# A two-layer transformer block on one core: 61 and 64 rows for the score matmuls, and the job slots written out

## The chip, the cores and the metric

One core of a Trainium2 chip runs the whole program. The metric is the device time of one execution in microseconds (us). Before the change the median of three runs is 736.52 us (735.36 to 746.31).

## The reference

The input x is 16 sequences of 256 tokens with 128 features. Layer A is causal attention with 16 heads of 8 features, then a residual and a normalisation:

```python
scores = jnp.einsum('bhqd,bhkd->bhqk', q, k) / jnp.sqrt(jnp.float32(HD))
scores = jnp.where(causal, -jnp.inf, scores)
attn = jax.nn.softmax(scores, axis=-1)
ctx = jnp.einsum('bhqk,bhkd->bhqd', attn, v)
x = _layernorm(x + ctx @ Wo + bo)
```

Layer B normalises its input with a gain and a shift, does full attention (no mask, with biases) in the same shapes, adds the residual, normalises again, and sends each token to the one of 8 experts with the largest gate logit (128 to 512 features, relu, 512 to 128). A residual and a last normalisation end it. The outputs are float32.

## The kernel before, in words

There are 32 jobs: jobs 0 to 15 are the sequences of layer A ("layer 0" in the code), jobs 16 to 31 those of layer B ("layer 1"). After them the experts run, over 39 tiles of 128 tokens that were gathered by expert.

**Scores with float32 precision from bf16.** q and k are split into three bf16 parts each (`first_qk`, `rest_qk`, `second_qk`, `third_qk`). The parts go to DRAM (`store_parts`) and come back (`load_ops`) so that six pairs of parts with 8 features lie below each other: 48 rows (`PAIR_ROWS`) of `q_ops` and `k_ops`. Eight heads lie in partitions 0 to 63, the other eight in partitions 64 to 127; each half is a row group of 64 rows (`ROWS_G`), and 48 of them hold parts. One matmul over 48 rows gives the scores of a head.

**The maximum first.** The scores are computed twice. The first time (`max_matmul`, L493, for layer 0 with mask matmuls at L500 that add -3e38 with 64 rows of `causal_g` and `shifted_b`), VectorE takes the negative row maximum (`reduce_unit`, L958). GpSimd splits it into three bf16 parts (`split_max`), TensorE turns it (`turn_max`), ScalarE copies it (`copy_max`), and SyncE's DMA puts it as three more rows (48 to 50) under the 48 (`load_max`). `k_ops` is filled with ones once, by GpSimd (L1414), so that the three rows of `k_ops` opposite the maximum are ones; the rows above them keep ones too and are not read. The second time (`exp_matmul`, L531, 51 rows, `M_ROWS`), the matmul gives scores minus maximum, transposed, and ScalarE writes the exponentials to `probs` (`exp_unit`, L793). In layer 0 GpSimd sets the masked half to zero (`mask_unit`, L1285). `probs_v` (L562) multiplies with v.

**Slots.** The engines run the same order, written by hand. In the slot of job n each engine does, by halves of the heads and units of 512 columns, the exponentials of job n, the maxima of jobs n+1 and n+2, the output and the residual of job n-1, and the input projections of job n+4. There are 6 units a half in layer 0 and 8 in layer 1. The two score matmuls of a unit are issued in turn, one in each half of the array. Waits are semaphore counts. `run_slots` issues slots -4 to 33: slots 4 to 11 are a loop of two passes with four slots a pass, slots 20 to 27 another; the others are straight code. In a loop the count is computed from the loop register, and `hold`, the wait of VectorE, GpSimd and SyncE in most steps, adds a semaphore increment behind a wait with such a count.

**Start.** SyncE issues the inputs and weights. GpSimd makes constants (22 steps, `CONST_STEPS`), VectorE zeroes `v_aug` and sets its ones. `load_ops` of the first four jobs waits for GpSimd's constants, later ones for the job's predecessor in the buffer (`AHEAD` = 4 buffers).

Of the kernel before, what the change touches and what calls it, by code (L numbers as in the profile page):

```python
# [28 lines left out]
U32 = mybir.dt.uint32  # L29
# [5 lines left out]
P = 128  # L35
# [4 lines left out]
JOBS = 2 * B  # L40
# [2 lines left out]
TOK = B * S  # L43
TERMS = 3
PAIR_ROWS = 6 * HD
M_ROWS = PAIR_ROWS + TERMS
LOAD_DMAS = 3
ROWS_G = P // 2
AHEAD = 4
# [16 lines left out]
def layer_of(job):  # L66
    return 0 if job < B else 1


def unit_base(job, layer):  # L70

    return job * (2 * UNITS[0]) if layer == 0 else job * (2 * UNITS[1]) - B * 2 * (UNITS[1] - UNITS[0])


def run_slots(eng, slot):

    for n in range(-AHEAD, 4):
        slot(n // 2, n % 2, n)
    with eng.Fori(1, 3) as i:
        for r in range(4):  # L80
            slot(2 * i + r // 2, r % 2, 4 + r)
    for n in range(12, 20):
        slot(n // 2, n % 2, n)
    with eng.Fori(5, 7) as i:
        for r in range(4):
            slot(2 * i + r // 2, r % 2, 20 + r)
    for n in range(28, 34):
        slot(n // 2, n % 2, n)


# [14 lines left out]
def hold(eng, sem, value):  # L105


    eng.wait_ge(sem, value)
    if not isinstance(value, int):
        eng.sem_inc(HOLDS[eng.engine], 1)  # L110
# [6 lines left out]
def seq_postln_kernel(nc, x, Wq, Wk, Wv, Wo, bo, ln1_g, ln1_b, ln2_g, ln2_b, wq, bq, wk, bk, wv, bv,  # L117
                      wo, bo1, gate_w, gate_b, w1, b1, w2, b2, out):
    with ExitStack() as ctx:
        def sb(name, shape, dt=F32):  # L120
            return ctx.enter_context(nc.sbuf_tensor(name, shape, dt))
# [4 lines left out]
        def sem(name):  # L126
            return ctx.enter_context(nc.semaphore(name))
# [42 lines left out]
        q_ops, k_ops = qk_ops[:, :, 0], qk_ops[:, :, 1]  # L170
# [30 lines left out]
        at = sb("at", [P, BLK, E])  # L201
# [51 lines left out]
        zeros_ready = sem("zeros_ready")  # L253
# [94 lines left out]
        def _(sp):  # L348
# [32 lines left out]
            def load_ops(i, par, n, d, hf):  # L381

                k, g, p = n + d, i + (par + d) // 2, (par + d) % 2
                if hf == 0:
                    hold(sp, parts_out[p], 16 * (g + 1))
                if k >= AHEAD:

                    hold(sp, exp_scored, unit_base(2 * i + par + d - AHEAD, layer_of(k - AHEAD)) + (hf + 1) * UNITS[layer_of(k - AHEAD)])
                else:
                    hold(sp, consts_ready, CONST_STEPS)  # L390

                heads = slice(hf * HH, (hf + 1) * HH)
                to = hf * ROWS_G
                for n_parts in (3, 2, 1):

                    src = parts_dram[p].rearrange("s d h t -> (s d) h t")
                    n_rows, apart = n_parts * HD, (2 * TERMS - n_parts) * HD
                    pair = bass.AP(src.tensor, src[0:1, heads].offset, [[H * S, n_rows], [apart * H * S, 2], [1, HH * S]])
                    sp.dma_start(qk_ops[to:to + n_rows, k % AHEAD].rearrange("p t h s -> p t (h s)"),
                                 pair).then_inc(ops_in[2 * p + hf], 16)  # L400
                    to += n_rows

            def load_max(i, par, n, d, hf):

                k, p = n + d, (par + d) % 2
                at = hf * ROWS_G + PAIR_ROWS
                hold(sp, m_rows_ready, 2 * (2 * i + par + d) + hf + 1)
                sp.dma_start(qk_ops[at:at + TERMS, k % AHEAD, 0].rearrange("s h t -> s (h t)"),
                             m_rows[:, hf]).then_inc(m_in[2 * p + hf], 16)
# [43 lines left out]
                if is_job(n + 1):  # L453
                    load_max(i, par, n, 1, 1)

            run_slots(sp, slot)


        @block.tensor
        def _(pe):  # L460
# [19 lines left out]
            def max_matmul(i, par, n, hf, u, a):  # L480

                d, of = max_half(hf)
                l, r = layer_of(n + d), (n + d) % AHEAD
                n_parts = max_parts(l, u)
                bank = ps_max[u % 2]
                at = of * ROWS_G
                if l == 1 or u < 4:
                    blk, nh, nk = (u // 4 if l == 1 else 1), 2, S
                else:
                    blk, nh, nk = 0, 4, P  # L490
                if a < nh:
                    h = (2 * (u % 4) if nh == 2 else 4 * (u - 4)) + a
                    last = nc.tensor.matmul(bank[:, a * nk:(a + 1) * nk], q_ops[at:at + PAIR_ROWS, r, h, blk * P:(blk + 1) * P],  # L493
                                            k_ops[at:at + PAIR_ROWS, r, h, 0:nk], start=(a == 0), stop=(a == n_parts - 1),
                                            skip_group_check=True)
                else:
                    lo = a - nh
                    cols = bank[:].rearrange("p (a s) -> p a s", a=nh)[:, :, nk - P + lo * ROWS_G:nk]
                    mask = causal_g[at:at + ROWS_G, 0:P - lo * ROWS_G].unsqueeze(1).to_broadcast([ROWS_G, nh, P - lo * ROWS_G])
                    last = nc.tensor.matmul(cols, shifted_b[at:at + ROWS_G, (1 - lo) * ROWS_G:(1 - lo) * ROWS_G + P], mask,  # L500
                                            start=False, stop=(a == n_parts - 1), skip_group_check=True)
                if a == n_parts - 1:
                    last.then_inc(max_scored, 1)
# [13 lines left out]
            def exp_matmul(i, par, n, hf, u, w):  # L517

                l, r = layer_of(n), n % AHEAD
                nw = exp_parts(l, u)  # L520
                bank = ps_exp[u % 2]
                at, end = hf * ROWS_G, hf * ROWS_G + M_ROWS
                if l == 1:
                    a, kb, w0, q0 = u // 4, u // 2 % 2, 2 * (u % 2), 0
                elif u % 3 < 2:
                    a, kb, w0, q0 = u // 3, 0, 2 * (u % 3), 0
                else:
                    a, kb, w0, q0 = u // 3, 1, 0, P
                nq = S - q0
                h = 2 * (w0 + w) + a  # L530
                last = nc.tensor.matmul(bank[:, w * nq:(w + 1) * nq], k_ops[at:end, r, h, kb * P:(kb + 1) * P],  # L531
                                        q_ops[at:end, r, h, q0:S], start=(w == 0), stop=(w == nw - 1),
                                        skip_group_check=True)
                if w == nw - 1:
                    last.then_inc(exp_scored, 1)
# [193 lines left out]
                step(i, par, n, 0)  # L729
                step(i, par, n, 1)  # L730

            run_slots(pe, slot)
            rank((JOBS + 2) // 2, 0, JOBS + 2)


# [49 lines left out]
        def _(act):  # L785
# [111 lines left out]
                step(i, par, n, 0)  # L897
                step(i, par, n, 1)

            run_slots(act, slot)  # L900


            pad_regions(act, range(1, E, 2))
# [36 lines left out]
        def _(dve):  # L940
# [184 lines left out]
            for a in range(2):  # L1125
                ins = nc.vector.memset(v_aug[:, :, :, a:H:2, 16 * a + HD:16 * a + HD + 1].rearrange("p j b h c -> p (j b) h c"), 1.0)
            ins.then_inc(zeros_ready, 1)

            def step(i, par, n, hf):

# [39 lines left out]
                step(i, par, n, 0)  # L1170
                step(i, par, n, 1)

            run_slots(dve, slot)
            for t in range(3):
                place((JOBS + 2) // 2, 0, JOBS + 2, t)

# [97 lines left out]
        def _(pool):  # L1274
# [182 lines left out]
                step(i, par, n, 0)  # L1457
                step(i, par, n, 1)

            run_slots(pool, slot)  # L1460
            hold(pool, row_tails, B)
            hold(pool, rows_ready, B)
            scatter_rows((JOBS + 2) // 2, 0, JOBS + 2)
# [82 lines left out]
```

## Time and profile before

| | |
|---|---|
| median of 3 runs (lowest, highest) | 736.52 us (735.36, 746.31) |
| the profiled execution, its own time | 741.66 us |
| its span in the profile | 739.5 us |
| TensorE busy | 617.1 us, 83% |
| VectorE, ScalarE, GpSimd busy | 65%, 56%, 59% |
| mean granted clock of TensorE | 0.900 |

How to read it: busy time is a share of the span; the granted clock is 1.00 at 2.4 GHz and 0.50 at 1.2 GHz, and a value between them is a mean over a stretch with both. "Issue" is idle time for which the profile shows no releaser. A group of instructions is named by its line, its engine and its tiles. PE is TensorE's matmul, PEld its weight load, DVE VectorE, ACT ScalarE, POOL GpSimd, SP SyncE.

### The profile page before, as it was taken

Reading aid. Unit: us, or ns where it says so; the run is one execution under the profiler, and the core shown is the slowest. Engines: PE = TensorE matmul, PEld = TensorE weight load, DVE = VectorE, ACT = ScalarE, POOL = GpSimd, SP = SyncE. Lnnn points to the kernel's source line nnn. Section 1 sums busy time; section 2 is a strip of 40 time slices with the busy share of each in tenths; the row PEclk is TensorE's granted clock in tenths of the full one; section 3 lists DMA queues with packets and bytes.
Section 4 is the critical chain, followed back from the end, with each engine's and each line's share of the span. In section 5 each row is a group of like instructions: output and inputs, shape, how many; then the busy total and the mean of one; then the engine's idle time right before and its main releaser. Section 6 shows DMA issues by size and latency. Waiting matters only on the chain.

```text
span 739.5 us, 20931 instructions
## 1 busy us (share of the span) xinstructions
PE 617.1 (83%) x6008; PEld 355.4 (48%) x6009; DVE 478.8 (65%) x1364; ACT 415.6 (56%) x974; POOL 437.5 (59%) x958
## 2 busy tenths in 40 slices
PE   2699999986989999897788888888888885399993
PEld 1354555553555555443333343344443343299992
DVE  1354777775577766767777777667767844367773
ACT  2124666564365654456666666666656663177772
POOL 6123777774577766643566565556554665257774
PEclk9999999999799987669988988889888998599997
DMA  4635576554255443444343443334333210423320
GB/s 119 113 78 132 142 188 136 116 113 95 60 112 118 88 88 88 87 88 89 81 95 82 78 93 87 94 88 96 84 83 81 49 46 16 139 86 93 89 72 14
DMA packets 76620, 68.35 MB, mean 92 GB/s; under 512 B 10724, under 2 KB 67703, under 8 KB 76544
## 3 DMA queue, kind: packets, MB, share of 16 engines
q1 hardware_dynamic: 67632, 55.79, 35.0%
q0 software_dynamic: 2960, 6.91, 2.5%
q10 hardware_dynamic: 5952, 4.73, 2.4%
q8 instruction: 36, 0.59, 0.3%
q14 instruction: 40, 0.33, 0.2%
HBM read 44.36 MB, written 22.71 MB: 91 GB/s over the span
## 4 chain that ended last, share of the span: by engine, by line
PE 70%; DVE 9%; issue 8%; ACT 5%; POOL 4%; DMA 2%; SPq 1%; DVEq 0%; POOLq 0%; ACTq 0%
PE ps_acc L562 15%; PE ps_max L493 15%; PE ps_max L500 5%; DVE negmax L958 5%; PE ps_x L610 5%; PE ps_mv L583 4%; PE ps_max L755 4%; PE ps_acc L620 4%; PE ps_acc L634 3%; PE ps_acc L767 3%; PE ps_exp L531 2%; PE ps_acc L627 2%; PE ps_mv L767 2%; PE ps_exp L755 2%; PE ps_x L602 2%
## 5 line engine op out<-in xcount | busy, mean ns | idle before, releaser
L958 DVE TENSOR_REDUCE negmax<-ps_max 128x2 f32<-128x512 f32 (+1 forms) x448 | 303.0, 684 | 165.8 <-PE ps_max L493 83.6
L793 ACT ACTIVATE probs<-ps_exp 128x512 f32<-128x512 f32 x448 | 259.2, 595 | 120.2 <-PE ps_exp L531 114.8
L493 PE MATMUL ps_max<-qk_ops 48*128 48x256 bf16 (+1 forms) x1024 | 188.9, 285 | 64.1 <-DVE negmax L958 37.6
L531 PE MATMUL ps_exp<-qk_ops 51*128 51x256 bf16 (+1 forms) x1024 | 179.4, 280 | 2.1 <-ACT probs L793 1.7
L493 PEld LDWEIGHTS ps_max<-qk_ops 48*128 48x128 bf16 x1024 | 65.5, 99 | 158.4 <-issue 70.4
L562 PE MATMUL ps_acc<-probs,v_aug 128*32 128x256 f32 (+1 forms) x2048 | 139.6, 395 | 0.2 <-ACT probs L793 0.2
L1285 POOL TENSOR_SCALAR_AFFINE_SELECT probs<-probs 128x256 f32<-128x256 f32 (+1 forms) x192 | 91.2, 486 | 60.1 <-ACT probs L793 58.5
L562 PEld LDWEIGHTS ps_acc<-probs,v_aug 128*32 128x32 f32 x2048 | 57.2, 117 | 61.1 <-issue 34.0
L500 PE MATMUL ps_max<-causal_g,shifted_b 64*128 64x256 bf16 (+2 forms) x384 | 83.8, 302 | 0.0
L1298 POOL CAST m_parts<-negmax 128x16 bf16<-128x16 f32 x64 | 12.7, 198 | 105.3 <-DVE negmax L958 97.9
L531 PEld LDWEIGHTS ps_exp<-qk_ops 51*128 51x128 bf16 x1024 | 64.8, 98 | 7.0 <-ACT probs L793 5.4
L610 PE MATMUL ps_x<-xT,w_in 128*128 128x256 f32 x128 | 50.0, 480 | 0.9 <-ACT xT L818 0.9
L1481 POOL DMA_INDIRECT out_dram<-zout,tokens x39 | 39.3, 1007 | 18.9 <-issue 10.2
L1385 POOL DMA_INDIRECT rows_dram<-rows,slot_u x32 | 33.2, 1036 | 17.8 <-DVE slot_u L1120 11.1
L500 PEld LDWEIGHTS ps_max<-causal_g,shifted_b 64*128 64x128 bf16 x384 | 38.5, 107 | 5.7
L1310 POOL TENSOR_TENSOR parts<-rest,parts 128x512 bf16<-128x512 f32 x32 | 37.0, 1157 | 3.3 <-ACT parts L841 2.9
L849 ACT ACTIVATE oT<-ps_acc 128x256 f32<-128x256 f32 x64 | 24.6, 385 | 23.1 <-PE ps_acc L562 23.0
L841 ACT ACTIVATE parts<-rest 128x512 bf16<-128x512 f32 x32 | 20.1, 629 | 23.7 <-DVE rest L967 13.5
L620 PE MATMUL ps_acc<-ident,oT 128*128 128x128 f32 x128 | 31.8, 335 | 2.0 <-ACT oT L849 1.8
L583 PE MATMUL ps_mv<-w_in,xT 128*128 128x128 f32 x128 | 30.0, 372 | 2.5 <-ACT m_rows L808 1.5
L610 PEld LDWEIGHTS ps_x<-xT,w_in 128*128 128x128 f32 x128 | 21.8, 211 | 21.0 <-issue 18.9
L755 PE MATMUL ps_max<-tT,wt 128*128 128x128 f32 x208 | 30.3, 292 | 1.1 <-issue 0.3
(143 smaller groups left out, 960.4 us busy)
## 6 DMA issues: line engine op xcount, KB each, us to landing
parts_dram<-parts SPq DMA_DIRECT2D x32, 384.0 KB, 3.3
qk_ops<-parts_dram SPq DMA_DIRECT2D x64, 192.0 KB
qk_ops<-parts_dram SPq DMA_DIRECT2D x64, 128.0 KB
trow<-rows_dram SPq DMA_DIRECT2D x39, 130.0 KB, 2.1
qk_ops<-parts_dram SPq DMA_DIRECT2D x64, 64.0 KB
x_dram<-yn SPq DMA_DIRECT2D x16, 129.0 KB, 5.5
xin<-x_dram SPq DMA_DIRECT2D x16, 129.0 KB, 2.3
xin<-in_L_attn_x_dram SPq DMA_DIRECT2D x16, 128.0 KB, 2.4
```

Of the source, the lines that this page charges most:

```text
L493: last = nc.tensor.matmul(bank[:, a * nk:(a + 1) * nk], q_ops[at:at + PAIR_ROWS, r, h, blk * P:(blk + 1) * P], k_ops[at:at + PAIR_ROWS, r, ...
L500: last = nc.tensor.matmul(cols, shifted_b[at:at + ROWS_G, (1 - lo) * ROWS_G:(1 - lo) * ROWS_G + P], mask, start=False, stop=(a == n_parts ...
L531: last = nc.tensor.matmul(bank[:, w * nq:(w + 1) * nq], k_ops[at:end, r, h, kb * P:(kb + 1) * P], q_ops[at:end, r, h, q0:S], start=(w == 0 ...
L562: last = nc.tensor.matmul(ps_acc[hf][32 * w:32 * w + 32, q0:S], v_aug[:, p, kb, h, :], rhs, start=(g == 0), stop=(g == 3), skip_group_chec ...
L583: last = nc.tensor.matmul(ps_mv[:, blk * P:(blk + 1) * P], xT[:, k % AHEAD, blk * P:(blk + 1) * P], w_in[:, layer_of(k), 2], start=True, s ...
L610: last = nc.tensor.matmul(ps_x[:, t * S:(t + 1) * S], w_in[:, layer_of(k), t], xT[:, k % AHEAD], start=True, stop=True, skip_group_check=True)
L620: last = nc.tensor.transpose(ps_acc[hf][:, blk * P:(blk + 1) * P], oT[:, hf, blk * P:(blk + 1) * P], ident[:])
L755: last = nc.tensor.matmul(bank[:, c * P:(c + 1) * P], wt[:, t % 3, c * P:(c + 1) * P], tT[:, t % 3], start=True, stop=True, skip_group_che ...
L793: nc.scalar.activation(probs[:, hf, u], ps_exp[u % 2][:], ACT.Exp, scale=SCALE).then_inc(exp_done, 1)
L958: nc.vector.tensor_reduce(dst, src, AX.X, ALU.max, negate=True).then_inc(max_reduced, 1)
L1285: nc.gpsimd.affine_select(out=v, in_=v, compare_op=ALU.is_ge, fill=zero_fill, base=0, pattern=pattern, channel_multiplier=-1).then_inc(mas ...
L1481: nc.gpsimd.indirect_dma_start(out=out_rows, out_offset=bass.IndirectOffsetOnAxis(ap=tokens[:, t % 6], axis=0), in_=zout[:, r], in_offset= ...
```

## The change

Three things change together.

- The matmul for the maximum reads 61 rows (`MAX_ROWS` = 64 - 3) in place of 48, the matmul for the exponentials 64 in place of 51. The three rows of the maximum lie at rows 61 to 63 of the half in place of 48 to 50. In between `q_ops` holds zeros, against ones in `k_ops`.
- VectorE writes these zeros once, at the start, over all four buffers of `q_ops`, and SyncE's first operand loads wait for it.
- `run_slots` has no loops: slots -4 to 33 are straight code for all engines.

```diff
-M_ROWS = PAIR_ROWS + TERMS
+MAX_ROWS = P // 2 - TERMS
...
-def run_slots(eng, slot):
-
-    for n in range(-AHEAD, 4):
-        slot(n // 2, n % 2, n)
-    with eng.Fori(1, 3) as i:
-        for r in range(4):
-            slot(2 * i + r // 2, r % 2, 4 + r)
-    for n in range(12, 20):
-        slot(n // 2, n % 2, n)
-    with eng.Fori(5, 7) as i:
-        for r in range(4):
-            slot(2 * i + r // 2, r % 2, 20 + r)
-    for n in range(28, 34):
+def run_slots(slot):
+
+    for n in range(-AHEAD, JOBS + 2):
         slot(n // 2, n % 2, n)
...
                 else:
+                    hold(sp, zeros_ready, 2 + AHEAD)
                     hold(sp, consts_ready, CONST_STEPS)
...
-                at = hf * ROWS_G + PAIR_ROWS
+                at = hf * ROWS_G + MAX_ROWS
                 hold(sp, m_rows_ready, 2 * (2 * i + par + d) + hf + 1)
...
-                    last = nc.tensor.matmul(bank[:, a * nk:(a + 1) * nk], q_ops[at:at + PAIR_ROWS, r, h, blk * P:(blk + 1) * P],
-                                            k_ops[at:at + PAIR_ROWS, r, h, 0:nk], start=(a == 0), stop=(a == n_parts - 1),
+                    last = nc.tensor.matmul(bank[:, a * nk:(a + 1) * nk], q_ops[at:at + MAX_ROWS, r, h, blk * P:(blk + 1) * P],
+                                            k_ops[at:at + MAX_ROWS, r, h, 0:nk], start=(a == 0), stop=(a == n_parts - 1),
...
-                at, end = hf * ROWS_G, hf * ROWS_G + M_ROWS
+                at, end = hf * ROWS_G, (hf + 1) * ROWS_G
...
             ins.then_inc(zeros_ready, 1)
+            for r in range(AHEAD):
+                nc.vector.memset(q_ops[:, r].rearrange("p h s -> p (h s)").bitcast(U32), 0).then_inc(zeros_ready, 1)
```

In all five engines the call is `run_slots(slot)`.

## Rows read from the trace of the kernel before

**Rows 1.** The page: busy time by engine, and TensorE's clock in 40 slices.

```profile
PE 617.1 (83%) x6008; PEld 355.4 (48%) x6009; DVE 478.8 (65%) x1364; ACT 415.6 (56%) x974; POOL 437.5 (59%) x958
...
PEclk9999999999799987669988988889888998599997
```

**Rows 2.** The page: the chain of waits that ended last, shares by engine.

```profile
PE 70%; DVE 9%; issue 8%; ACT 5%; POOL 4%; DMA 2%; SPq 1%; DVEq 0%; POOLq 0%; ACTq 0%
```

**Rows 3.** One slot each: us; busy (instructions) of PE, PEld, DVE, ACT, POOL; PEclk, DMA share, GB/s.

```profile
50.70:72.50 21.80, 21.05 (x154) 10.95 (x158) 9.61 (x21) 9.24 (x19) 9.10 (x22) 1.00 0.50 116
72.50:88.60 16.10, 15.80 (x190) 8.94 (x182) 11.21 (x30) 9.62 (x22) 11.05 (x27) 1.00 0.52 136
88.60:103.50 14.90, 13.90 (x174) 8.21 (x174) 11.09 (x29) 9.47 (x22) 11.18 (x28) 1.00 0.73 176
...
178.30:203.90 25.60, 17.87 (x174) 10.08 (x174) 11.47 (x30) 9.66 (x22) 11.40 (x29) 0.73 0.31 66
203.90:218.80 14.90, 13.95 (x174) 8.19 (x174) 11.23 (x29) 9.45 (x22) 11.12 (x28) 1.00 0.48 108
...
264.10:282.40 18.30, 16.92 (x174) 9.60 (x174) 11.38 (x31) 10.06 (x22) 12.42 (x30) 0.81 0.39 88
282.40:301.10 18.70, 16.41 (x138) 8.66 (x138) 12.66 (x32) 9.82 (x22) 11.68 (x26) 0.72 0.37 79
301.10:324.20 23.10, 21.08 (x150) 9.82 (x150) 14.49 (x35) 10.56 (x23) 12.41 (x30) 0.56 0.43 83
324.20:343.20 19.00, 16.18 (x150) 7.37 (x150) 14.05 (x34) 12.07 (x26) 7.18 (x20) 0.82 0.33 71
...
360.50:378.30 17.80, 14.59 (x160) 7.17 (x160) 13.52 (x38) 12.18 (x27) 9.17 (x21) 1.00 0.40 85
378.30:398.50 20.20, 17.41 (x160) 8.04 (x160) 14.96 (x42) 12.41 (x28) 11.77 (x24) 0.83 0.35 83
```

**Rows 4.** Timeline of POOL around 178 us: start, length, instruction, idle before it.

```profile
177.44 0.72 POOL L1343 TENSOR_TENSOR yn<-again_y,minus_half 128x2 f32<-128x2 f32 x1 [0.28 <-POOL again_y L1339]
184.72 0.20 POOL L1298 CAST m_parts<-negmax 128x16 bf16<-128x16 f32 x1 [6.56 <-issue]
```

**Rows 5.** Waits from 178 to 190 us: who waited for whom, total, times, longest.

```profile
PE ps_mv L575 <- POOL m_parts L1304: 6.6, 1, 6.6
ACT m_rows L808 <- PE ps_mv L575: 6.4, 1, 6.4
```

**Rows 6.** DMA queues from 178 to 186 us: packets, MB, share of 16 engines.

```profile
q14 instruction: 2, 0.02, 1.0%
```

**Rows 7.** Timeline of POOL: its first step in job 24's slot.

```profile
477.57 0.20 POOL L1298 CAST m_parts<-negmax 128x16 bf16<-128x16 f32 x1
```

**Rows 8.** L531 in 50:75, 77:100, 360:378 us: duration min/median/max in ns, first, last.

```profile
L531 PE MATMUL ps_exp<-qk_ops x36: 283/311/418, 51.5 to 73.9; 51*128 51x128 bf16 x20, 51*128 51x256 bf16 x16
L531 PE MATMUL ps_exp<-qk_ops x52: 216/227/280, 77.6 to 99.6; 51*128 51x128 bf16 x28, 51*128 51x256 bf16 x24
L531 PE MATMUL ps_exp<-qk_ops x32: 267/269/280, 360.7 to 377.1; 51*128 51x256 bf16 x32
```

**Rows 9.** L493 in 360:378 us; a mask matmul in the timeline.

```profile
L493 PE MATMUL ps_max<-qk_ops x32: 266/269/280, 360.7 to 377.1; 48*128 48x256 bf16 x32
176.53 0.27 PE L500 MATMUL ps_max<-causal_g,shifted_b 64*128 64x256 bf16 x1
```

**Rows 10.** Timelines of DVE, POOL and SP at the start.

```profile
1.28 1.76 DVE L1123 MEMSET v_aug<- 128x2048 f32 x1 [1.15 <-PEq L1530]
8.21 0.69 DVE L967 TENSOR_TENSOR rest<-ps_x,parts 128x512 f32<-128x512 f32 x1 [4.93 <-ACT parts L830]
4.38 3.98 POOL L1414 MEMSET qk_ops<- 128x1024 uint32 x4
12.68 1.18 POOL L1310 TENSOR_TENSOR parts<-rest,parts 128x512 bf16<-128x512 f32 x1
18.26 2.20 SPq L399 DMA_DIRECT2D qk_ops<-parts_dram  x6
```

More of the change, by code:

```diff
@@ L454, in slot @@
                     load_max(i, par, n, 1, 1)
-            run_slots(sp, slot)
+            run_slots(slot)
         @block.tensor
@@ L730, in slot @@
                 step(i, par, n, 1)
-            run_slots(pe, slot)
+            run_slots(slot)
             rank((JOBS + 2) // 2, 0, JOBS + 2)
@@ L898, in slot @@
                 step(i, par, n, 1)
-            run_slots(act, slot)
+            run_slots(slot)
             pad_regions(act, range(1, E, 2))
@@ L1171, in slot @@
                 step(i, par, n, 1)
-            run_slots(dve, slot)
+            run_slots(slot)
             for t in range(3):
@@ L1458, in slot @@
                 step(i, par, n, 1)
-            run_slots(pool, slot)
+            run_slots(slot)
             hold(pool, row_tails, B)
```

## The prediction

> **What bounds the kernel now.** Read the page's totals and its clock line first [rows 1]. TensorE (PE) is busy 83% of the span and no other engine reaches 70%, so the core's clock matters: the tenths of PEclk fall to 6 near a quarter of the span, to 6 to 8 in the middle, and to 8 in most slices of layer 1. Then the chain of waits [rows 2]: 70% of it is PE, and 8% is "issue", time in which nothing visible is waited for. That 8% is worth a look, since the edit that writes the slots out can only act there.
>
> Third, the stretches of one slot each [rows 3]. A slot is cut where ScalarE starts the first exponential of a job. A layer-0 slot takes 14.9 us with 174 matmuls at full clock (2.4 GHz); a layer-1 slot takes 17.8 us with 160 matmuls at full clock, and 20.2 us with the same 160 at a granted clock of 0.83. Of the slots of jobs 17 to 28, four are of the first kind (17.3 to 17.8 us) and eight of the second (seven of 20.1 to 20.3 us, and job 28 with 18.1). Jobs 13 to 16, where one layer gives way to the other, are worst: 79.1 us at clocks from 0.56 to 0.82. And job 8's slot takes 25.6 us, between neighbours of 14.9 with the same 174 matmuls.
>
> Fourth, that slot close up. GpSimd (POOL) ends an operation at 178.16 and starts the next at 184.72, after 6.56 us released by "issue" [rows 4]; PE waited for it, ScalarE behind PE [rows 5]. The operation that came late is the first of POOL's slot 8, so of the second pass through the loop over jobs 4 to 11, and two instruction fetches of the queue q14 lie in that stretch [rows 6]. So the loop's jump back leaves POOL without code. The layer-1 loop has its jump back before job 24: there POOL's first step starts at 477.57 with no idle before it [rows 7].
>
> Last, the start. The page's clock says 1.0 there, but its record begins late: the exponentials' score matmuls with 256 columns take up to 418 ns before 75 us, and never over 280 ns after 77 us; 280 is the length at full clock also in layer 1 [rows 8]. So job 0's slot and most of what lies ahead of it run at 1.2 GHz, although PE is busy for 21.05 of 21.8 us in it [rows 3]. Being busy is not enough to get the clock.
>
> **The change, part by part.** *Written-out slots.* The stall and what follows it cost 25.6 - 14.9 = 10.7 us: 6.6 of wait, and the rest because the clock is at 1.2 GHz for a while after the pause (granted 0.73). Straight code has no jump, and none of the straight slots (0 to 3, 12 to 19, 28 on) has an idle of this kind. I take -10.7 us. The bounds are 0 (the fetch is late wherever it is) and -10.7. The second loop gives 0, as [rows 7] show. The counters in a register and the extra semaphore increments behind each counted wait go from the loop's slots; they are worth 0, since looped and straight slots both take 14.9 us [rows 3], job 2's and job 9's among them. The page "Runtime: NRT & Kernel Launch" of the Trainium skill (section "Instruction fetch mechanics") says that a taken branch to a block that is no longer held forces a fetch before execution goes on. Taken for every jump back it would give two stalls and a gain of 21.4 us; the trace shows one, and the one goes into the sum.
>
> *61 and 64 rows in place of 48 and 51.* 2048 score matmuls keep their number, columns and weight columns. Their duration does not change: 48 and 51 rows both take 269 ns at full clock, and a mask matmul with 64 rows and 256 columns takes 0.27 us too [rows 8, 9]. That is 0 us directly. The only way to a gain is the clock: the array does a quarter more multiplications in each of these matmuls (61/48 = 1.27, 64/51 = 1.25), for nothing. Whether the chip counts rows when it grants the clock, no row of before shows by itself. For it speaks that the grant does not follow the busy share: job 0's slot is 97% busy at 1.2 GHz, job 15's 91% busy at 0.56, job 18's 82% busy at 1.00 [rows 3]. It also follows from the two kinds of layer-1 slot that the balance is marginal: the same instructions keep the clock in one slot and lose it in the next. I take it that rows count, in part or in full. Then, by places:
>
> - Start. Jobs 0 and 1 take 21.8 + 16.1 = 37.9 us against 2 x 14.9 = 29.8: 8.1 us is the most. The first exponentials still start cold, and the clock comes before 75.7 us only if denser work comes first; I take half, -4.
> - Jobs 13 to 16. At full clock I put them at 15, 16, 17.3 and 17.8 (layer 0's slot, something between, layer 1's): 66.1 of 79.1 us. 13.0 is the most, 0 the least. The thin matmuls of the switch are hardly helped; I take -5.
> - Jobs 17 to 28. A slot with a fall of the clock costs 20.2 - 17.8 = 2.4 us more, and eight have one: 19 us at most. Three of them freed, or all of them shortened by a third: -7. I take less than half because the thinnest part of the slot stays thin: there the PE waits for the reduction (the maximum) and no row helps.
>
> *Zeros.* VectorE gets four memsets of 128x1024 words. The v_aug memset of 128x2048 takes 1.76 us, so 0.88 each; POOL's four of this size take 3.98, so 1.0 each [rows 10]. They end at 6.8 to 7.3 us, and VectorE's next operation starts at 8.21. Its result is wanted by POOL, which is in its own chain of constants until 12.68 [rows 10]: if the cover at 8.21 were gone, some 3 us more would stand behind it. If the two engines' memsets disturbed each other one for one, it would be +3.5 us; the v_aug memset ran beside POOL's short operations with no sign of it, so 0. SyncE's new wait ahead of the first operand loads is met about 11 us before they are issued at 18.26 [rows 10]; behind it on SyncE stand the parts' store and the next inputs, which stay as they are. The maximum's rows go to partitions 61 to 63 with the same DMA: 0.
>
> **The sum.** -10.7 - 4 - 5 - 7 = -26.7 us. The profiled execution took 741.7 us (span 739.5), 5.2 over the median of 736.5; it would come to 715. The runs differ by what the clock does (735.4 to 746.3), and a run near the median has some two falls fewer (5.2 / 2.4), so a little less to get back: of the 16 us of clock I count 13. 736.5 - 10.7 - 13 = 712.8: **713 us**. About 15 us, 2%, is what can be told from no change. By bounds: all clock terms at their most give 736.5 - 10.7 - 40 = 686; none gives 726.
>
> **Rivals.**
> 1. *Rows do not count for the clock.* Then only the stall goes: 736.5 - 10.7 = 726 us, give or take 4 for where the falls come to lie, as all later work moves against them. For it: the grant could go by the columns that pass or by the blocks of rows in use, and 48 rows occupy the same half of the array as 64. Against it: nothing but that the slots of layer 1 are near the edge. 33%. The page "TensorE: Matmul & The Clock Gate" of the Trainium skill (Part 1) says that the clock is granted by how busy PE has been; by that rule extra rows do nothing, and this is the rival's case. Busy time alone does not fit job 0's slot, as read above.
> 2. *The stall stays.* If POOL's code comes late for another reason than the jump, slot 8 keeps its 25.6 us, and the time is 736.5 without the rows' help and 723 with it. Against it: it is at the one place where the code jumps. 6%.
> 3. *Straight code starves POOL or PE (slower).* 16 slots more must be fetched while they run, over the same DMA engines that carry up to 176 GB/s there [rows 3]. A late block costs what it costs in slot 8: 10.7 us. It takes three of them to end slower: 736.5 - 10.7 + 32.1 = 758 us; with one the gain is just gone. Against it: the straight layer-0 slots ahead of job 4 have the densest DMA of the kernel and show no late block. 4%.
>
> **How the numbers follow.** The forecast has 57%. Low end: the clock terms reach 28 of their 40 us, 736.5 - 10.7 - 28 = 698. High end: 731, rival 1 with its 4 and one more fall of the clock. Left out are the best cases of the forecast (5%), the worse half of rival 2 (3%), rival 3 (4%) and tails of rival 1 (6%). The bound of 2% is at 722: nine tenths of the forecast and a tenth of rivals 1 and 2 lie below, so 0.55 faster; slower is rival 3 and a mishap at the start, 0.05; the rest, 0.40, is within 2%. The forecast's own range is 698 to 724.
>
> **What would show it.** No POOL idle of microseconds by "issue" in job 8's slot, and a slot of 14.9 there at clock 1.00: the stall's step. Score matmuls of 269 ns: rows are free. The last score matmul of over 400 ns clearly before 75 us; fewer layer-1 slots of 20.2, and jobs 13 to 16 together under 76 us: rows count. If these three are as before while job 8's slot is 14.9, it is rival 1. A "rest" of VectorE later than 8.3 us would show that the zeros cost something.

## The result and the profile after

The changed kernel takes 697.99 us (696.18 to 698.74 in four runs) against 735.94 us (735.22 to 746.31): a ratio of 0.9484, with a 95% interval of 0.9456 to 0.9512. It is faster by 5.2%. The forecast was 713 us, so the gain is 38 us where 23 were forecast, and the range of 698 to 731 misses the time at its lower edge. The profiled execution took 696.18 us, with a span of 694.3 us against 739.5. (The medians are over all executions of a kernel, the ratios leave the disturbed, longer ones out, with none given where too few were left, and the profiles of e5, e8 and e12 below are of such longer ones.)

The page answers to [rows 1] and [rows 2]: busy time by engine, the clock in 40 slices, and the chain of waits by engine.

```profile
PE 574.8 (83%) x6008; PEld 339.3 (49%) x6009; DVE 485.5 (70%) x1368; ACT 413.8 (60%) x974; POOL 436.1 (63%) x958
...
PEclk9999999999999998989999999999999996699997
...
PE 70%; DVE 11%; issue 7%; ACT 5%; POOL 4%; DMA 2%; SPq 1%; DVEq 0%; POOLq 0%
```

The instruction counts are the same but for VectorE's four memsets. PE is busy for 42 us less with the same 6008 matmuls, and the clock line has lost its digits of 6 and 7 ahead of the experts' stage. So the same work ran at a higher clock. The slots show where. Below are those of jobs 0, 8, 14, 15, 16, 19 and 20; the columns are those of [rows 3]: length, busy us (instructions) of PE, PEld, DVE, ACT and POOL, clock, DMA share, GB/s.

```profile
50.60:68.20 17.60, 16.53 (x166) 9.27 (x166) 9.68 (x21) 9.09 (x20) 9.04 (x22) 1.00 0.52 129
172.30:187.20 14.90, 13.90 (x174) 8.22 (x174) 11.10 (x30) 9.52 (x21) 11.13 (x29) 1.00 0.50 110
262.50:279.70 17.20, 14.87 (x138) 7.90 (x138) 12.30 (x32) 9.84 (x23) 11.59 (x26) 0.80 0.38 84
279.70:295.00 15.30, 12.92 (x150) 6.78 (x150) 13.94 (x35) 9.80 (x22) 12.24 (x30) 1.00 0.58 110
295.00:314.10 19.10, 16.14 (x150) 7.26 (x150) 14.21 (x35) 12.20 (x27) 7.21 (x20) 0.82 0.43 86
349.10:367.00 17.90, 14.66 (x160) 7.18 (x160) 14.74 (x42) 12.27 (x28) 11.79 (x24) 1.00 0.46 100
367.00:385.90 18.90, 15.95 (x160) 7.46 (x160) 14.83 (x42) 12.23 (x27) 11.64 (x24) 0.91 0.43 91
```

Job 0's slot takes 17.6 us (21.8 before), job 8's 14.9 (25.6), job 15's 15.3 (23.1), and job 20's 18.9 with a fall of the clock to 0.91 on average, where such a slot took 20.2 at 0.83. Of the slots of jobs 17 to 28 three have a fall, where eight had one. By stages of the two profiled executions, jobs 0 and 1 give 5.5 us (37.9 to 32.4), job 8 gives 10.7, jobs 13 to 16 give 12.2 (79.1 to 66.9), jobs 17 to 28 give 15.5 (230.2 to 214.7), and the rest 1.3, which makes the 45.2 us between the spans.

POOL's timeline at job 8's slot answers to [rows 4]: the late operation now starts with no idle before it.

```profile
170.90 0.71 POOL L1336 TENSOR_TENSOR yn<-again_y,minus_half 128x2 f32<-128x2 f32 x1
171.57 0.20 POOL L1291 CAST m_parts<-negmax 128x16 bf16<-128x16 f32 x1
```

The durations of the score matmuls (minimum, median, maximum in ns, first and last start) answer to [rows 8] and [rows 9]:

```profile
L522 PE MATMUL ps_exp<-qk_ops x16: 282/352/418, 51.4 to 58.7; 64*128 64x128 bf16 x8, 64*128 64x256 bf16 x8
L522 PE MATMUL ps_exp<-qk_ops x86: 215/228/281, 60.9 to 99.8; 64*128 64x128 bf16 x44, 64*128 64x256 bf16 x42
L522 PE MATMUL ps_exp<-qk_ops x32: 267/269/281, 331.6 to 347.9; 64*128 64x256 bf16 x32
...
L484 PE MATMUL ps_max<-qk_ops x32: 266/269/281, 331.6 to 347.9; 61*128 61x256 bf16 x32
```

61 and 64 rows take 269 ns, as 48 and 51 did: the extra rows cost nothing. From 60.9 to 99.8 us none is longer than 281 ns; before, lengths of over 400 ns went on to 74 us. And the zeros, on DVE and POOL, answer to [rows 10]:

```profile
6.64 0.91 DVE L1120 MEMSET qk_ops<- 128x1024 uint32 x1 [0.16 <-issue]
7.74 0.69 DVE L958 TENSOR_TENSOR rest<-ps_x,parts 128x512 f32<-128x512 f32 x1 [0.19 <-ACT parts L821]
...
12.66 1.18 POOL L1303 TENSOR_TENSOR parts<-rest,parts 128x512 bf16<-128x512 f32 x1
```

The four memsets take 0.91 us each, with 0.16 us between them, and end at 7.55 us, 0.2 us ahead of VectorE's next operation; POOL's takes its turn at 12.66 as before.

### The profile page after: what moved, and what is told of

It is laid out like the page before. It is cut to its first block, busy times and chain, and to the rows that moved or that the text cites. A ratio compares the mean times of both kernels' runs of the same rounds, so it can differ in the third digit from the quotient of the medians.

```text
span 694.3 us, 18832 instructions
## 1 busy us (share of the span) xinstructions
PE 574.8 (83%) x6008; PEld 339.3 (49%) x6009; DVE 485.5 (70%) x1368; ACT 413.8 (60%) x974; POOL 436.1 (63%) x958
## 4 chain that ended last, share of the span: by engine, by line
PE 70%; DVE 11%; issue 7%; ACT 5%; POOL 4%; DMA 2%; SPq 1%; DVEq 0%; POOLq 0%
PE ps_acc L553 15%; PE ps_max L484 14%; DVE negmax L949 7%; PE ps_max L491 6%; PE ps_x L601 6%; PE ps_max L746 4%; PE ps_acc L611 3%; PE ps_mv L574 3%; PE ps_acc L625 3%; PE ps_acc L758 3%; PE ps_exp L522 2%; DVE rest L962 2%; PE ps_exp L746 2%; PE ps_acc L618 2%; PE ps_mv L758 2%
## 5 line engine op out<-in xcount | busy, mean ns | idle before, releaser
L484 PE MATMUL ps_max<-qk_ops 61*128 61x256 bf16 (+1 forms) x1024 | 176.9, 270 | 67.1 <-DVE negmax L949 39.9
L522 PE MATMUL ps_exp<-qk_ops 64*128 64x256 bf16 (+1 forms) x1024 | 168.0, 266 | 2.1 <-ACT probs L784 1.7
L484 PEld LDWEIGHTS ps_max<-qk_ops 61*128 61x128 bf16 x1024 | 64.3, 97 | 153.4 <-issue 79.0
L553 PE MATMUL ps_acc<-probs,v_aug 128*32 128x256 f32 (+1 forms) x2048 | 128.3, 369 | 0.2 <-ACT probs L784 0.2
L553 PEld LDWEIGHTS ps_acc<-probs,v_aug 128*32 128x32 f32 x2048 | 54.5, 111 | 53.3 <-issue 23.5
L491 PE MATMUL ps_max<-causal_g,shifted_b 64*128 64x256 bf16 (+2 forms) x384 | 80.1, 291 | 0.0
L522 PEld LDWEIGHTS ps_exp<-qk_ops 64*128 64x128 bf16 x1024 | 62.8, 95 | 7.0 <-ACT probs L784 5.4
L601 PE MATMUL ps_x<-xT,w_in 128*128 128x256 f32 x128 | 48.2, 464 | 0.9 <-ACT xT L809 0.9
L611 PE MATMUL ps_acc<-ident,oT 128*128 128x128 f32 x128 | 29.0, 310 | 2.7 <-ACT oT L840 2.7
L902 ACT ACTIVATE midT<-ps_max,wt 128x128 f32<-128x128 f32 x104 | 29.5, 367 | 2.7 <-PE ps_max L746 2.0
```

The costliest lines, as they stand in the source:

```text
L553: last = nc.tensor.matmul(ps_acc[hf][32 * w:32 * w + 32, q0:S], v_aug[:, p, kb, h, :], rhs, start=(g == 0), stop=(g == 3), skip_group_chec ...
L601: last = nc.tensor.matmul(ps_x[:, t * S:(t + 1) * S], w_in[:, layer_of(k), t], xT[:, k % AHEAD], start=True, stop=True, skip_group_check=True)
L611: last = nc.tensor.transpose(ps_acc[hf][:, blk * P:(blk + 1) * P], oT[:, hf, blk * P:(blk + 1) * P], ident[:])
```

## The experiments

The theory was that the gain has two independent parts: the late code after the jump back before job 8, and array rows that count when the clock is granted. The first rival was that rows do not count, and that straight code, which moves all later work against the clock's changes, gave the whole.

All runs, with the stages of their profiled execution (length in us; granted clock):

| kernel | median, us (range) | ratio to before, 95% | jobs 0, 1 | job 8 | jobs 13-16 | jobs 17-28 |
|---|---|---|---|---|---|---|
| before | 735.94 (735.22-746.31) | | 37.9 | 25.6 | 79.1; 0.72 | 230.2; 0.88 |
| changed | 697.99 (696.18-698.74) | 0.948 (0.946-0.951) | 32.4 | 14.9 | 66.9; 0.90 | 214.7; 0.98 |
| e0_after_again | 699.51 (695.77-699.98) | 0.948 (0.942-0.953) | 32.4 | 14.9 | 66.8; 0.90 | 217.1; 0.96 |
| e1_straight_only | 728.61 (727.36-741.43) | 0.987 (0.975-1.000) | 37.0 | 14.8 | 79.0; 0.72 | 230.2; 0.88 |
| e2_rows_only | 713.87 (709.31-716.17) | 0.969 (0.960-0.978) | 32.0 | 26.2 | 68.3; 0.88 | 214.7; 0.98 |
| e3_pool_straight | 733.61 (724.85-739.82) | 0.989 (0.973-1.005) | 32.2 | 15.1 | 79.1; 0.72 | 230.1; 0.88 |
| e5_pool_pairs | 728.53 (714.53-731.45) | none given | 36.2 | 15.1 | 70.3; 0.85 | 234.9; 0.85 |
| e4_exp_rows_only | 704.95 (695.36-714.27) | none given | 32.2 | 14.9 | 65.5; 0.92 | 217.9; 0.95 |
| e6_55_58 | 706.35 (696.90-711.95) | 0.944 (0.935-0.954) | 32.6 | 14.8 | 73.0; 0.81 | 218.1; 0.95 |
| e8_straight_fill128 | 699.95 (687.86-704.61) | none given | 36.1 | 14.9 | 61.8; 1.00 | 211.4; 1.00 |
| e9_straight_fill32 | 706.56 (703.64-719.03) | 0.951 (0.944-0.958) | 32.5 | 14.9 | 65.4; 0.92 | 222.0; 0.93 |
| e7_after_fill | 688.53 (687.81-689.73) | 0.935 (0.929-0.940) | 32.0 | 14.9 | 61.7; 1.00 | 211.5; 1.00 |
| e10_fill_start | 687.22 (684.96-688.98) | 0.933 (0.928-0.938) | 29.5 | 14.9 | 61.8; 1.00 | 211.5; 1.00 |
| e11_second_loop | 706.58 (702.38-711.50) | 0.957 (0.951-0.963) | 31.3 | 14.9 | 72.5; 0.81 | 224.2; 0.93 |
| e12_dve_straight | 701.97 (695.78-706.69) | 0.945 (0.938-0.953) | 32.8 | 14.8 | 70.5; 0.85 | 216.6; 0.96 |
| e13_before_second_loop | 732.46 (724.56-734.09) | 0.986 (0.978-0.994) | 32.4 | 14.9 | 76.2; 0.75 | 234.3; 0.88 |
| e14_dve_shifted | 700.60 (696.64-708.08) | 0.942 (0.935-0.949) | 31.7 | 14.9 | 65.6; 0.92 | 221.8; 0.93 |

The runs were taken in four groups (e1, e2, e3, e5; e4, e6, e8, e9; e0, e7, e10, e11; e12 to e14), in which the kernel before stood at 739.06, 742.4, 737.1 and 741.79 us. So ratios are compared across groups, and medians only within one. The stages are those of one execution each.

### The two parts, one at a time

e1 is the kernel before with straight slots (`run_slots` as in the change, all else as before).

> Before, with all slots written out; score matmuls keep 48 and 51 rows. Theory (rows count for the clock, the jump's stall is separate): job 8's slot goes from 25.6 to 14.9 us and nothing else is gained but 0.1 to 0.2 us in a looped slot, so 724 to 726 us; job 0's slot stays near 21.8, and layer 1 keeps slots of 20.2. Rival (rows do not count; the whole gain of 38 us came from straight code and from where the clock's changes came to lie): 698 us, with layer-1 slots as in the changed kernel.

Its stages (jobs 0 and 1, 13 to 16, 17 to 28), columns as above:

```profile
50.60:87.60 37.00, 35.95 (x340) 19.51 (x340) 20.75 (x49) 18.84 (x40) 20.08 (x49) 1.00 0.54 129
251.70:330.70 79.00, 70.45 (x612) 35.51 (x612) 52.54 (x127) 42.38 (x89) 43.58 (x106) 0.72 0.40 81
330.70:560.90 230.20, 195.21 (x1904) 92.13 (x1904) 174.10 (x477) 146.21 (x309) 132.53 (x266) 0.88 0.41 89
```

728.6 us, above the 724 to 726 of the theory, with the kernel before 3 us higher in that group than in the first runs: job 8's slot is 14.8 us, and every other stage stands to within 1 us where it stood before. The rival, which had all of the gain here, falls.

e2 is the changed kernel with the old `run_slots`.

> The changed kernel with the loops of before put back; 61 and 64 rows, zeros and the maximum's rows at the top as changed. Theory: the stall of 6.6 us and the cold stretch behind it come back and all else stays, so 698 + 10.7 + 0.6 = 709 us, job 8's slot 24 to 26 us, job 0's slot 17.5. Rival (rows do not count): 736 us. If the denser matmuls also shorten the cold stretch behind the stall, 706.

713.9 us, above the 709 of the theory; its profiled execution took 709.3. Its stages with denser matmuls are those of the changed kernel, and POOL's stall is back, somewhat longer (7.31 us of idle, a slot of 26.2). Taken beside e1, e2 is 15 us faster although it has the stall that e1 lacks. By ratios straight slots alone give 1.3% (interval 0 to 2.5) and rows alone 3.1% (2.2 to 4.0), 4.4% in all against the 5.2% of both together; what is missing lies within the intervals. POOL's timeline and the slot:

```profile
179.48 0.20 POOL L1301 CAST m_parts<-negmax 128x16 bf16<-128x16 f32 x1 [7.31 <-issue]
...
172.30:198.50 26.20, 17.71 (x174) 10.00 (x174) 11.48 (x30) 9.66 (x22) 11.36 (x29) 0.74 0.32 65
```

### Whose code is late, and why

`run_straight` is the call without loops.

```diff
 # e3: GpSimd alone
-            run_slots(pool, slot)
+            run_straight(slot)
 # e5: GpSimd alone, four passes of two slots
-    with eng.Fori(1, 3) as i:
-        for r in range(4):
-            slot(2 * i + r // 2, r % 2, 4 + r)
+    with eng.Fori(2, 6) as i:
+        for r in range(2):
+            slot(i, r, 4 + r)
```

> Before, with the slots of GpSimd alone written out; the four other engines keep their loops. Theory (the late code is GpSimd's alone): as with all written out, 725 us, no idle of GpSimd by issue at job 8. Rival (another engine's jump is as late and was hidden behind GpSimd's): a stall of 1 to 6 us stays at job 8, 728 to 736 us.

> Before, with GpSimd's loop over jobs 4 to 11 as four passes of two slots in place of two passes of four: three jumps back, each over half the code. Theory (the stall is the fetch of code that is no longer held, and half the body is held): no stall, 725 us. Rival 1 (every jump back costs the fetch): three stalls, at jobs 6, 8 and 10, 736 + 2 x 10.7 = 757 us. Rival 2 (the stall has nothing to do with the jump but with the amount of code up to there): one stall, 736 us.

Both lose the stall. In e5, with three jumps back in place of one, POOL's first step of job 8 has no idle before it (timeline):

```profile
170.69 0.20 POOL L1314 CAST m_parts<-negmax 128x16 bf16<-128x16 f32 x1
```

So a jump back does not cost a stall each time. That is what the theory says of code that is still held; but two slots in place of four also move the end of the body, and e14 below shows that a move alone can take a stall away, so e5 does not show that it is the length that counts. What does go with the stall is the number of instruction fetches of the queue q14 in the whole execution: 40 in each of the four kernels with a stall (before, e2, e11, e13), 33 to 37 in the thirteen without. Before, e3 and e5:

```profile
q14 instruction: 40, 0.33, 0.2%
q14 instruction: 34, 0.28, 0.2%
q14 instruction: 33, 0.27, 0.1%
```

Their times, 733.6 and 728.5 us, are less clear, and e3 misses its 725 for a reason of its own. Its stage of jobs 2 to 7 took 97.5 us in place of 89.7: in job 6's slot the clock fell with no engine stalled ahead of it. Two stretches of e3:

```profile
141.00:146.00 5.00, 4.07 (x56) 2.65 (x51) 3.67 (x7) 3.58 (x8) 4.31 (x11) 0.98 0.80 148
146.00:150.00 4.00, 4.00 (x34) 1.58 (x30) 1.91 (x6) 1.58 (x3) 1.75 (x6) 0.50 0.49 143
```

With 48 and 51 rows layer 0 is near the edge too. A fall of the clock in jobs 2 to 12 with no engine stalled ahead of it shows in three of the seven profiles of kernels with 48 and 51 rows (e3, e5 and e13), and in none of the ten with more. These are few, and in e6, with 55 and 58 rows, it fell in job 13's slot, still of layer 0, which took 24.3 us.

### How many rows, and where

```diff
 # e4: the maximum's matmuls read 48 rows
-q_ops[at:at + MAX_ROWS, r, h, ...
+q_ops[at:at + PAIR_ROWS, r, h, ...
 # e6
-MAX_ROWS = P // 2 - TERMS
+MAX_ROWS = 55
...
-                at, end = hf * ROWS_G, (hf + 1) * ROWS_G
+                at, end = hf * ROWS_G, hf * ROWS_G + MAX_ROWS + TERMS
```

> The changed kernel, but the maximum's matmuls read 48 rows again; those of the exponentials keep 64. Half of the extra rows are left. Theory (every row counts): between all straight with 48 and 51 rows (728.6) and the changed kernel (698.0), 705 to 720 us, cold time in jobs 13 to 28 between 99 and 24 us. Rival (what counts is a full row group, 64 rows): also half. Rival 2 (only the denser of the two halves of the array counts): 698.

> The changed kernel with 55 and 58 rows (MAX_ROWS = 55), so about half of the extra rows in each matmul and no row group full. Theory (every row counts, in proportion): 705 to 720 us, near e4. Rival (a step where the row group is full): 728, as with 48 and 51 rows.

705.0 and 706.4 us, at the lower end of what every row in proportion would give. 55 and 58 rows fill no row group, and the ratio of e6 (0.944) is that of the changed kernel (0.948) within the intervals: there is no step at a full group. The stage of jobs 17 to 28 in e4 and e6:

```profile
312.40:530.30 217.90, 181.17 (x1904) 86.31 (x1904) 172.50 (x477) 145.50 (x308) 132.77 (x266) 0.95 0.43 94
...
320.90:539.00 218.10, 181.26 (x1904) 86.46 (x1904) 173.22 (x477) 145.26 (x309) 132.56 (x266) 0.95 0.43 93
```

Half of the rows give a clock of 0.95 where none give 0.88. All of them give 0.96 to 0.98 (changed, e0, e2, e12) and once 0.93 (e14). So half of the rows cannot be told from all by these runs: that the gain is in proportion is not shown, nor that the last rows add anything.

### Rows or busy time

e8 and e9 add to e1 four matmuls at the turn of each slot, where PE waits for VectorE. They differ in their rows alone; `ROWS` stands for 128 in e8 and 32 in e9.

```diff
+            def fill(n):
+                pe.wait_ge(m_rows_ready, 2 * (n + 1) + 2)
+                for _ in range(2):
+                    nc.tensor.matmul(ps_mv[:, 0:4 * P], ones_b[0:ROWS, 0:P], ones_b[0:ROWS, 0:P].unsqueeze(1).to_broadcast([ROWS, 4, P]),
+                                     start=True, stop=True, skip_group_check=True)
...
+                    if (hf, u) in ((1, 7), (0, 0)) and 12 <= n + hf <= 30:
+                        fill(n - 1 + hf)
```

> All straight, 48 and 51 rows, and in slots 11 to 30 four extra matmuls each (ones times ones, 128 rows, 128 x 512 columns, into a free bank, read by nobody) at the two places where the PE waits for VectorE at the turn of the slot. Theory (the clock falls because the array does too little there, and rows are only one way to give it work): the falls of jobs 17 to 28 go (19 us), those of 13 to 16 in part (5 to 12), the extra matmuls are hidden in the wait: 698 to 705 us. Rival (the extra matmuls are in the way, 4 x 0.21 us a slot): 728 - 10 + 16 = 730 or more.

> As the run with the extra matmuls of 128 rows, but of 32 rows: same number, same columns, same time on the PE, a quarter of the rows. Theory (rows count): little of the gain is left, 718 to 728 us. Rival (PE's busy time or the columns that pass count, not the rows): the same time as with 128 rows, about 700.

The extra matmuls by line, and the stage of jobs 17 to 28; e8 first:

```profile
L459 PE MATMUL ps_mv<-ones_b 128*128 128x512 bf16 x76 | 23.0, 384 | 0.0
...
313.00:524.40 211.40, 184.03 (x1947) 87.73 (x1948) 172.57 (x477) 144.98 (x309) 132.76 (x266) 1.00 0.44 97
```

```profile
L459 PE MATMUL ps_mv<-ones_b 32*128 32x512 bf16 x76 | 22.8, 379 | 0.0
...
313.10:535.10 222.00, 197.24 (x1947) 90.56 (x1948) 173.19 (x477) 145.46 (x308) 132.71 (x266) 0.93 0.42 92
```

Same 76 matmuls, same columns, 23.0 and 22.8 us of busy time, and the clock is 1.00 with 128 rows and 0.93 with 32. It is no chance of one execution: the mean clock of the whole kernel was 0.958 to 0.975 in the four executions of e8 and 0.936 to 0.945 in the four of e9. So rows count by themselves. The Trainium skill's page "TensorE: Matmul & The Clock Gate" (Part 1) says that the clock goes by how busy PE has been; that is not the whole rule for this kernel, since the extra matmuls were as busy in e9 as in e8. Whether busy time counts beside the rows is open: e9 gained over e1 (706.6 us, where 718 to 728 were expected), and it adds both. My account of it, argued and not tested, is a miscount of rows: 4 x 512 columns x 32 rows are 65,536 row-columns at the turn, and the change itself adds 13 rows x 256 columns x 4 matmuls, 13,312 a unit, so 53,248 in the four units there, about as much. e8's median of 700 us hides that the falls of jobs 13 to 28 are gone; its fastest execution took 687.9 us. The last extra matmuls come at the turn to job 30, and in the profile the clock falls 2 us into job 31's slot, which takes 19.4 us in place of 13.4 (e12, without extra matmuls, has a fall there too, 16.1 us).

### What is left, and a faster version

e7 puts the 128-row matmuls into the changed kernel, to the turn of job 31. e10 adds 36 of them in PE's wait for the first operands and 22 more, one each after units of slots -2 to 0.

> The changed kernel itself, timed beside the three others of this call: 696 to 699 us if this chip is like the first, up to 704 if, as in the last runs, the kernel before stands at 742 in place of 736.

> The changed kernel with the four extra matmuls of 128 rows at the turn of each slot from 11 to 31. Theory (a thin place at the turn of the slot is all that is left of the falls in jobs 13 to 28, and the extra matmuls stay in the wait of the PE): no cold time in jobs 13 to 31, jobs 13 to 16 in 61.8 us in place of 66.9, 17 to 27 in 195.6 in place of 199.0, so 8.5 us less than the changed kernel, 687 to 690 us. Rival (they delay the score matmul behind them by 0.1 to 0.4 us a slot): 2 to 8 us of that are lost, 692 to 698.

> As e7_after_fill, and 36 extra matmuls in the PE's wait for the first operands (12 to 24 us) and one more after most units of slots -2 to 0. Theory (the clock can be had before the first scores, and the work after it then keeps it): slots -2 to 0 go at full clock, job 0's exponentials start 3 to 8 us earlier and its slot takes 15 in place of 17.5: 680 to 685 us. Rival (the first slots are too thin to keep the clock, and the extra matmuls lengthen them by 0.2 to 0.4 us each): 690 to 696.

The changed kernel, taken again beside them, took 699.5 us, e7 688.5, e10 687.2. The stages of jobs 13 to 16 and 17 to 28 in e7, both at full clock:

```profile
247.40:309.10 61.70, 56.76 (x640) 28.97 (x632) 51.43 (x126) 41.47 (x89) 43.28 (x106) 1.00 0.52 103
309.10:520.60 211.50, 183.79 (x1947) 87.75 (x1948) 169.42 (x477) 145.02 (x309) 133.11 (x266) 1.00 0.45 97
```

e7 is 11 us faster than the changed kernel, 6.5% faster than the kernel before, and its extra matmuls cost nothing that shows: 17.8 us a slot, as without them. e10 lies between its theory (680 to 685) and its rival (690 to 696). The clock was up from 21 us, but the first exponentials started at 51.2 us against 51.1, and it fell again before them, at 0.53 from 41 to 51 us (stretches of e10):

```profile
24.00:41.00 17.00, 16.14 (x102) 8.30 (x100) 9.60 (x18) 2.80 (x6) 2.25 (x7) 1.00 0.54 103
41.00:51.00 10.00, 9.96 (x40) 4.18 (x37) 4.58 (x8) 1.46 (x4) 1.41 (x7) 0.53 0.47 89
```

Its only gain is in jobs 0 and 1 (29.5 against 32.0 us). The 1.3 us to e7 are within the spread of either.

### The second loop

e11 is the changed kernel with the loop over jobs 20 to 27 put back; e12 the same with VectorE's slots straight; e13 the kernel before with only the first loop written out; e14 is e11 with a hundred waits, met at once, ahead of VectorE's slot -2. Two waits go into one instruction, so the body lies 50 instructions further on and not the 100 of the expectation (the pages count 19,928 instructions in e14 and 19,878 in e11):

```diff
+                if n == -2:
+                    for _ in range(100):
+                        dve.wait_ge(zeros_ready, 1)
```

> The changed kernel with only the loop over jobs 20 to 27 put back. Theory (the forecast gave this loop 0): within 2 us of the changed kernel, no idle of GpSimd by issue at job 24. Rival (its jump is late too): a stall of 6 us and a cold stretch at job 24, 706 to 709.

> As e11_second_loop, but VectorE's slots are all straight; the four others keep the loop over jobs 20 to 27. Theory (the 5.0 us idle of VectorE at job 24 is its own jump back): no idle by issue at job 24, 698 to 701 us as the changed kernel. Rival (another engine's code is late and VectorE only shows it): idle of microseconds stays at job 24, 704 to 708 us.

> The kernel before (48 and 51 rows) with the loop over jobs 4 to 11 written out and the loop over jobs 20 to 27 kept. Theory (VectorE's straight code ahead of the loop is longer than in the kernel before, so the loop's body lies elsewhere in the fetched blocks): an idle of VectorE by issue at job 24, 4 to 6 us, and 733 to 740 us. Rival (the stall at job 24 needs the denser matmuls or their timing): no such idle, 726 to 730 us.

> As e11_second_loop, with 100 waits that are met at once ahead of VectorE's slot -2, in a stretch in which it is idle: the body of its loop lies 100 instructions further on. Theory (it is the place of the body in the fetched blocks that decides): the idle of VectorE at job 24 changes, to none or to another length; without it 698 to 702 us. Rival (the jump back of this loop is always late by 5 us): the idle of 5.0 us stays, 706 us.

706.6, 702.0, 732.5 and 700.6 us; as e11 was taken in another group, it stands beside e12 and e14 by ratio, 0.957 to 0.945 and 0.942. VectorE's timeline where job 24 begins, in e11, e13 and e14:

```profile
451.30 0.69 DVE L954 TENSOR_REDUCE negmax<-ps_max 128x2 f32<-128x512 f32 x1 [5.00 <-issue]
```

```profile
469.88 0.69 DVE L953 TENSOR_REDUCE negmax<-ps_max 128x2 f32<-128x512 f32 x1 [4.94 <-issue]
```

```profile
442.88 1.28 DVE L954 TENSOR_REDUCE negmax<-ps_max 128x2 f32<-128x512 f32 x2
```

The idle of 5 us is VectorE's own (gone in e12), does not need the denser matmuls (there in e13), and goes when the body lies fifty instructions further on (e14). The fetches of q14 go with it, e11 first, then e14:

```profile
q14 instruction: 40, 0.33, 0.2%
q14 instruction: 35, 0.29, 0.2%
```

So e11's theory fell in its time and its rival held, with the stall on VectorE; GpSimd has none there. The other three theories held in what the traces show; the times of e12 and e13 lie 1.0 us above and 0.5 us below what they expected.

## Why the prediction was wrong

**The stall: right.** -10.7 us were forecast for job 8's slot, and 10.7 were found between the profiles. e1, which is rival 1's case built, measured 728.6 us against its 726 give or take 4. That GpSimd's jump back leaves it without code was right too (e3, and the fetches). The rule of the Trainium skill on taken branches ("Runtime: NRT & Kernel Launch", section "Instruction fetch mechanics") was set aside for the second loop with a 0. That 0 was read from [rows 7] and held. But that the loop had no stall in the kernel before was an accident of where its code lay: e11 and e13 show the same loop with a stall of 5 us, on VectorE, once VectorE's code ahead of it has another length. The condition in that rule, that the target is no longer held, fits these runs.

**Straight slots worth 0 otherwise: nearly.** Jobs 4 and 6 took 15.1 us in the loop and take 14.9 now; jobs 2 to 7 and 9 to 12 give 0.7 us together. The step read two slots of 14.9 and took them for all.

**Rows cost nothing: right.** 269 ns before and after. **The zeros cost nothing: right**, with 0.2 us of cover left where 0.9 to 1.4 were counted, as VectorE's next operation came earlier than before. **SyncE's wait: right.** The loads were issued at 18.1 us.

**Rows count for the clock: right, and mis-sized.** This is the step that failed, in two terms of the sum: -5 for jobs 13 to 16 and -7 for jobs 17 to 28; the -4 for the start was near. Between the two profiles the three measured 5.5, 12.2 and 15.5, 33.2 us where 16 were forecast, and the 16 were then cut to 13 for the median. Two single executions flatter the terms, as the one before was 5 us over its median. On the averages of all profiles without extra matmuls, 48 and 51 rows against 61 and 64 (for jobs 17 to 28 without e11 and e13, whose stall lies there), they are about 3, 8 and 14, 25 in all. The medians leave 27 of the 38 us to them. So the term of the switch was 8 where 5 stood, and that of layer 1 was 14 where 7 stood.

- *Jobs 17 to 28.* I gave this term less than half of its bound of 19, "because the thinnest part of the slot stays thin". It does not: four units of score matmuls lie in it, and each got denser. A fall also became shorter, 18.9 us a slot at 0.91 in place of 20.2 at 0.83, and two slots or more in a row now keep the clock, where one did between falls. The forecast counted neither.
- *Jobs 13 to 16.* "The thin matmuls of the switch are hardly helped" took 5 of 13.0; 12.2 were had between the two profiles, 8 on the averages. In the kernels with 48 and 51 rows and no extra matmuls the stage takes 79.1, 79.0, 79.1, 76.2 and once 70.3 us (before, e1, e3, e13, e5), in those with 61 and 64 rows 65.6 to 72.5. e8, at 61.8, shows that the full-clock time was lower than the 66.1 that I put.
- *Start.* 5.5 between two profiles is chance in part. Jobs 0 and 1 take 32.2 to 37.9 us in the seven profiles with 48 and 51 rows (34.9 on average; before, e1, e3, e5, e8, e9, e13) and 31.3 to 32.8 in the seven with 61 and 64 (32.1 on average; changed, e0, e2, e7, e11, e12, e14). So the term is about 3, and the forecast of 4 was close.

One of these four units of the changed kernel, at the turn to job 22 (timeline of PE): the wait for the reduction is still there, and a denser matmul of each kind stands behind it.

```profile
404.01 0.27 PE L484 MATMUL ps_max<-qk_ops 61*128 61x256 bf16 x1 [0.91 <-DVE negmax L949]
404.02 0.28 PE L522 MATMUL ps_exp<-qk_ops 64*128 64x256 bf16 x1
```

**The range.** Its low end let the clock terms reach 28 of their 40 us; 38 - 10.7 = 27.3 were found on the medians. That is as much as the low end allowed: its own sum, 736.5 - 10.7 - 28, gives 697.8, written as 698, and 697.99 lies between the two. So on which side of the edge the time fell is chance; that it lay at the edge is not. The terms had been taken at 40% of their bounds, where the switch and layer 1 came to some 64% and 76% on the averages. The high end does not add up either: 726 + 4 and one more fall of 2.4 is 732, not 731.

**Rivals.** Rival 1 (rows do not count, 33%) is refuted by e1 with e2 and the changed kernel, and by e8 with e9. Rival 2 (the stall stays) and rival 3 (straight code starves an engine) did not come: no engine idles for 1.5 us or more by "issue" in jobs 0 to 31 of the changed kernel, with eight more slots of code to fetch (the prediction wrote 16, which are all slots of the two loops; the code of four of each had to be fetched before, too).

**Open.** Whether the second half of the rows adds anything (e4, e6), whether TensorE's busy time counts beside the rows (e9), whether e5 lost its stall by the length or by the place of its loop's body, and why layer 0 keeps the clock in some profiles and loses it in others, was not tested. Whether the content of the operands plays a part was not either: the extra rows' products are zero, and they count all the same.

## What to carry to other kernels

When the granted clock of the bounding engine falls in stretches where it waits, look for array work that costs no time: rows that a row group has free (zeros against ones), or a matmul into a free bank in the wait. 19 us of falls in eight slots looked like the cost of waiting; more work in the array alone gave all of them back (e7: 211.5 us for jobs 17 to 28, before 230.2). And a loop of a few passes with a long body can cost more at its one jump back than it saves; whether it does changed here with the place of the code by fifty instructions, so read the trace again after any change. The count of instruction fetches shows it.

## What the runs showed of the hardware

- At equal count, columns and busy time (76 matmuls, 23.0 and 22.8 us) 128 rows held the clock at 1.00 and 32 rows at 0.93 over jobs 17 to 28 (e8, e9). Rows that multiply zeros count: the same stage ran at 0.88 before and in e1, at 0.98 in the changed kernel.
- A matmul of 256 columns takes 269 ns at full clock with 48, 51, 61 or 64 rows.
- A stall after a jump back, with 40 instruction fetches in the execution where kernels without it have 33 to 37, cost 6.56 us (GpSimd, before), 7.31 (GpSimd, e2), 5.00 and 4.94 (VectorE, e11 and e13). Before, it took job 8's slot from 14.9 to 25.6 us in all, more than half as much again as the idle itself, since the clock went to 1.2 GHz behind the pause.
- The first stretch in which the page prints a clock of 1.0 ran at 1.2 GHz: matmuls of up to 418 ns tell it. Where no record of the clock exists yet, durations are the evidence.
- A hundred waits in a row on VectorE added 50 instructions (19,928 against 19,878): two went into each.
